# Row tiles asked for ahead of the last adjacency blocks, another order of splits in the last layer, and an output taken from PSUM

### Which function is being tuned?

```python
# layers 0 and 2
norm = ((abs(adj) or adj).sum(-1) + 1e-6) ** -0.5     # layer 0 sums abs(adj), layer 2 adj
f_hom = (adj @ ((x @ theta) * norm)) * norm
out = elu(gate * f_hom + (1 - gate) * (x @ W_h))      # gate = sigmoid(x @ W_t + b_t)
# layer 1
curr = x @ W.T; out = conv_w[0] * curr
for k in 1, 2, 3: curr = (adj / adj.sum(2)) @ curr; out += conv_w[k] * curr
out = leaky_relu(out + conv_b, 0.2)
# layer 3
out = adj @ (x @ weight) + bias
# after each
x = layernorm(x + out)
```

### Which lines change?

Three things. The second 2 MB load of the second graph's adjacency is issued later in GpSimd's program, behind a semaphore that SyncE raises once all row tiles are issued. At the head of the last layer, ScalarE and VectorE split the units of the first graph ahead of the parts and residuals beside them. At the end, side of the last pair (tiles 6 and 7) is split into two parts and added in PSUM by two matmuls with the identity, the last unit is split by VectorE in two halves, tile 4 goes through the weight before the last unit, and tiles 6 and 7 are normalised by VectorE straight from PSUM, each with its own power on GpSimd.

```diff
 
 
-UNITS_BEFORE = ((2, 2, 2, 2, 4, 4, 4, 4), (2, 2, 2, 2, 3, 3, 4, 4))
+UNITS_BEFORE = ((2, 2, 2, 2, 4, 4, 4, 4), (2, 2, 2, 2, 3, 3, 4, 5))
+
+
+ENDING = (6, 7)
 
...
         load_small = sem("load_small")
         staged = [sem(f"staged{r}") for r in range(STAGES)]
+        rows_issued = sem("rows_issued")
         reload_rows = [sem(f"reload_rows{s}") for s in range(SLOTS)]
...
                     sp.dma_start(second_weight, weights[:, FIRST]).then_inc(load_second, 16)
                     first_there(ROWS_BEHIND)
+            sp.sem_inc(rows_issued, 1)
             sp.dma_start(constants[:, D:], small[:, D:]).then_inc(load_small, 16)
...
             sp.dma_start(out[done.slot], xs[done.slot][:, :, :]).then_inc(stored, 16)
             done = STEPS[-1]
-            for u in range(PAIRS):
+            for u in range(PAIRS - 1):
                 sp.wait_ge(act_x.sem, act_x.at(done, u + 1))
                 sp.sem_inc(waits_apart, 1)
-                tiles = slice(2 * u, 2 * u + 2 if u < PAIRS - 1 else T - 1)
-                sp.dma_start(out[done.slot, :, tiles, :], xs[done.slot][:, tiles, :]).then_inc(stored, 16)
-
-            sp.wait_ge(end_normalised, 1)
-            sp.sem_inc(waits_apart, 1)
-            sp.dma_start(out[done.slot, :, T - 1, :], xs[done.slot][:, T - 1, :]).then_inc(stored, 16)
+                sp.dma_start(out[done.slot, :, 2 * u:2 * u + 2, :],
+                             xs[done.slot][:, 2 * u:2 * u + 2, :]).then_inc(stored, 16)
+            for n, t in enumerate(ENDING):
+                sp.wait_ge(end_normalised, n + 1)
+                sp.sem_inc(waits_apart, 1)
+                sp.dma_start(out[done.slot, :, t, :], xs[done.slot][:, t, :]).then_inc(stored, 16)
             sp.wait_ge(stored, 16 * (2 + PAIRS))
...
 
 
+            def out_bank_free(step, t):
+                n = step.slot * T + t
+                if n >= len(out_banks):
+                    pe.wait_ge(dve_last.sem, dve_last.at(FINAL[0], n - len(out_banks) + 1))
+
+
+            def add_side(step, t):
+                out_bank_free(step, t)
+                pe.wait_ge(act_identity.sem, 1)
+                pe.wait_ge(pool_side_lo.sem, 1)
+                b = f_buffer(FINAL[0], 0)
+                for part in (f_hi, f_lo):
+                    nc.tensor.matmul(out_bank(step, t), identity_r[:, :], part[:, b, t, :], start=part is f_hi, stop=False)
+
+
             def through_last_weight(step, t):
                 pe.wait_ge(dve_unit.sem, dve_unit.at(step, UNITS_BEFORE[step.slot][t]))
                 n = step.slot * T + t
+                begun = step.slot == 1 and t in ENDING
                 if n == 0:
                     pe.wait_ge(w_lo_made, MATRICES - 1)
                     pe.wait_ge(dve_f.sem, dve_f.at(FRONT[-1], T))
                     pe.wait_ge(dve_logit.sem, dve_logit.at(FRONT[-1], T))
                     pe.wait_ge(dve_xt.sem, dve_xt.at(FRONT[-1], PAIRS))
-                if n >= len(out_banks):
-                    pe.wait_ge(dve_last.sem, dve_last.at(FINAL[0], n - len(out_banks) + 1))
+                if not begun:
+                    out_bank_free(step, t)
                 tile = slice(t * P, (t + 1) * P)
                 parts = [(z_part, w_part, k) for k in range(K)
                          for z_part, w_part in ((xt_hi, w_hi), (xt_hi, w_lo), (xt_lo, w_hi))]
                 for n, (z_part, w_part, k) in enumerate(parts):
                     last = nc.tensor.matmul(out_bank(step, t), z_part[:, k, tile], w_part[:, k, FIRST_PLACE[LAST], :],
-                                            start=n == 0, stop=n == len(parts) - 1)
+                                            start=n == 0 and not begun, stop=n == len(parts) - 1)
                 last.then_inc(pe_x.sem, 1)
...
                 unit(two, 1, general)
                 unit(two, 2, general)
-                for t in range(T // 2):
+                for t in range(5):
                     through_last_weight(two, t)
                 unit(two, 3, general)
-                for t in range(T // 2, T):
+                for t in ENDING:
+                    add_side(two, t)
+                for t in range(5, T):
                     through_last_weight(two, t)
...
                     act.wait_ge(pe_x.sem, pe_x.at(FINAL[0], UNITS[step.slot][i][1]))
                 nc.scalar.activation(unit_of(xt_hi, step, i), unit_source(step, i), ACT.Copy).then_inc(act_unit.sem, 1)
+
+
+            def high_side():
+                act.wait_ge(identity_steps, 2)
+                nc.scalar.activation(identity_r[:, :], identity[:, :], ACT.Copy).then_inc(act_identity.sem, 1)
+                act.wait_ge(pe_unit.sem, pe_unit.at(FINAL[0], len(UNITS[0])))
+                act.wait_ge(pool_side.sem, pool_side.at(FINAL[1], PAIRS))
+                nc.scalar.activation(pair(f_hi[:, f_buffer(FINAL[0], 0)], PAIRS - 1), pair(side, PAIRS - 1),
+                                     ACT.Copy).then_inc(act_side.sem, 1)
 
...
             def normalise(step, u):
 
-                for t in (2 * u, 2 * u + 1) if (step.place, u) != (len(ORDER) - 1, PAIRS - 1) else (2 * u,):
+                for t in (2 * u, 2 * u + 1):
                     act.wait_ge(pool_shift.sem, pool_shift.at(step, u + 1))
...
             normalise(done, 1)
             exponential(done, 3)
+            unit(one, 0)
             part(two, 0)
-            unit(one, 0)
             part(two, 1)
+            unit(one, 1)
             normalise(done, 2)
             part(two, 2)
-            unit(one, 1)
+            unit(one, 2)
             normalise(done, 3)
             part(two, 3)
-            unit(one, 2)
+            unit(one, 3)
             normalise(one, 0)
-            unit(one, 3)
             normalise(one, 1)
             unit(two, 0)
             normalise(one, 2)
             unit(two, 1)
             normalise(one, 3)
             unit(two, 2)
+            high_side()
             normalise(two, 0)
             unit(two, 3)
             normalise(two, 1)
             normalise(two, 2)
-            normalise(two, 3)
 
...
                 nc.vector.tensor_tensor(unit_of(xt_lo, step, i), unit_source(step, i),
                                         unit_of(xt_hi, step, i).bitcast(F32), ALU.subtract).then_inc(dve_unit.sem, 1)
+
+
+            def last_unit(step):
+                dve.wait_ge(act_unit.sem, act_unit.at(step, 4))
+                for n, t in enumerate(ENDING):
+                    nc.vector.tensor_tensor(xt_lo[:, :, t * P:(t + 1) * P],
+                                            unit_source(step, 3)[:, :, n * P:(n + 1) * P],
+                                            xt_hi[:, :, t * P:(t + 1) * P].bitcast(F32),
+                                            ALU.subtract).then_inc(dve_unit.sem, 1)
+
+
+            def variance(step, t):
+                n = t - ENDING[0]
+                dve.wait_ge(pe_x.sem, pe_x.at(step, t + 1))
+                dve.wait_ge(dve_mean.sem, dve_mean.at(step, PAIRS - 1))
+                nc.vector.bn_stats(stats[:, n, :], out_bank(step, t)).then_inc(dve_stats.sem, 1)
+                dve.wait_ge(dve_stats.sem, dve_stats.at(step, PAIRS + n))
+                nc.vector.bn_aggr(mean_var[:, t, :], stats[:, n, :]).then_inc(dve_mean.sem, 1)
+                dve.wait_ge(dve_mean.sem, dve_mean.at(step, PAIRS + n))
+                nc.vector.tensor_scalar(rstd[:, t:t + 1], mean_var[:, t, 1:2], LN_EPS, None, ALU.add).then_inc(dve_var.sem, 1)
 
...
             done, one, two = FRONT[-1], FINAL[0], FINAL[1]
             residual(done, 2)
+            unit(one, 0)
             part(two, 0)
+            unit(one, 1)
             residual(done, 3)
-            unit(one, 0)
             part(two, 1)
-            unit(one, 1)
             part(two, 2)
+            unit(one, 2)
+            read_out(one, range(0, 2))
             part(two, 3)
-            unit(one, 2)
-            read_out(one, range(0, 4))
+            read_out(one, range(2, 4))
             unit(one, 3)
             unit(two, 0)
             read_out(one, range(4, 8))
             unit(two, 1)
             unit(two, 2)
-            read_out(two, range(0, 4))
-            unit(two, 3)
-            read_out(two, range(4, 8))
-
-            end = STEPS[-1]
-            dve.wait_ge(pool_shift.sem, pool_shift.at(end, PAIRS))
-            nc.vector.tensor_scalar(xs[end.slot][:, T - 1, :], y_buffer(end, PAIRS - 1)[:, 1, :], rstd[:, T - 1:T],
-                                    shift[:, T - 1:T], ALU.mult, ALU.add).then_inc(end_normalised, 1)
+            read_out(two, range(0, 5))
+            last_unit(two)
+            read_out(two, range(5, 6))
+            for t in ENDING:
+                variance(two, t)
+            for n, t in enumerate(ENDING):
+                dve.wait_ge(pool_rstd.sem, pool_rstd.at(two, PAIRS + n))
+                nc.vector.tensor_scalar(xs[two.slot][:, t, :], out_bank(two, t), mean_var[:, t, 0:1], rstd[:, t:t + 1],
```

(24 more changed lines are left out.)

### Where does the old version spend its time?

The page is one execution under the profiler, slowest core; times in us unless marked ns, Lnnn a source line. Parts: engine busy times, 40 slices in busy tenths (PEclk is TensorE's granted clock), DMA queues, the critical chain, the costliest instruction groups (busy, mean ns, idle before and its releaser), DMA issues.

```text
span 318.3 us, 5768 instructions; the slowest of 8 cores (315.5 to 318.3 us)
## 1 busy us (share of the span) xinstructions
PE 293.1 (92%) x2116; PEld 274.9 (86%) x2116; DVE 215.7 (68%) x473; ACT 168.2 (53%) x359; POOL 123.4 (39%) x214
## 2 busy tenths in 40 slices
PE   2699898979989899999999999999999999989990
PEld 1588797868979899999999999989998998878990
DVE  0679289768997775368764437684797569964463
ACT  2679759787666342124532202497269873643332
POOL 0243627226648500015840001435133423866633
PEclk9999999999999999999999999999999999999996
DMA  7999999981000000000000000000000000000032
GB/s 154 279 349 321 307 309 332 309 275 63 2 1 2 0 2 0 2 0 2 1 2 0 2 0 2 0 2 2 2 0 3 0 0 3 0 0 2 16 151 100
DMA packets 6845, 23.85 MB, mean 75 GB/s; under 512 B 672, under 2 KB 1056, under 8 KB 6560
## 3 DMA queue, kind: packets, MB, share of 16 engines
q1 hardware_dynamic: 4608, 15.08, 15.4%
q0 software_dynamic: 2208, 8.39, 8.6%
HBM read 21.37 MB, written 2.10 MB: 74 GB/s over the span
## 4 chain that ended last, share of the span: by engine, by line
PE 56%; DVE 17%; DMA 12%; issue 5%; POOL 4%; ACT 3%; SPq 1%; DVEq 0%; POOLq 0%; ACTq 0%
PE product_ps L561 33%; DMA stage_adj<-in_adj_rows 8%; PE x_ps L494 6%; PE product_ps L611 6%; DMA adj<-in_adj_t 4%; DVE y L1083 2%; PE product_ps L494 2%; DVE mixed L1050 2%; DVE y L1079 2%; PE logit_ps L508 2%; PE product_ps L508 2%; PE turn_ps L451 2%; DVE xt_lo L971 2%; PE x_ps L631 1%; DVE stats L1097 1%
## 5 line engine op out<-in xcount | busy, mean ns | idle before, releaser
L561 PE MATMUL product_ps<-f_hi,adj 128*128 128x256 f32 x640 | 158.0, 287 | 3.0 <-DVE side L1029 1.1
L561 PE MATMUL product_ps<-f_lo,adj 128*128 128x256 f32 x640 | 155.1, 283 | 0.0
L561 PEld LDWEIGHTS product_ps<-f_hi,adj 128*128 128x128 f32 x640 | 122.6, 192 | 4.9 <-DVE side L1029 1.5
L561 PEld LDWEIGHTS product_ps<-f_lo,adj 128*128 128x128 f32 x640 | 122.8, 192 | 0.0
L1231 POOL TENSOR_SCALAR rstd<-mean_var 128x2 f32<-128x2 f32 x32 | 8.6, 268 | 129.8 <-DVE mean_var L1102 129.0
L785 ACT ACTIVATE x<-y,shift,rstd 128x256 f32<-128x256 f32 x63 | 34.4, 593 | 43.9 <-POOL shift L1237 43.9
L685 ACT ACTIVATE xt_hi<-turn_ps 128x512 fp32r<-128x512 f32 x24 | 14.0, 594 | 42.6 <-PE turn_ps L451 42.6
L1015 DVE SCALAR_TENSOR_TENSOR f_lo<-product_ps,norms,f_hi 128x256 fp32r<-128x256 f32 x40 | 19.2, 480 | 25.4 <-ACT f_hi L873 25.1
L873 ACT ACTIVATE f_hi<-product_ps,norms 128x256 fp32r<-128x256 f32 x32 | 14.5, 471 | 34.9 <-PE product_ps L561 34.9
L1029 DVE SCALAR_TENSOR_TENSOR side<-product_ps,norms,side 128x256 f32<-128x256 f32 x48 | 22.6, 475 | 9.7 <-PE product_ps L561 9.7
L494 PE MATMUL x_ps<-w_hi,xt_hi 128*128 128x512 f32 (+1 forms) x64 | 24.5, 383 | 4.0 <-DVE w_lo L1108 3.8
(11 more groups left out here) (126 smaller groups left out, 598.4 us busy)
## 6 DMA issues: line engine op xcount, KB each, us to landing
stage_adj<-in_adj_rows SPq DMA_DIRECT2D x16, 512.0 KB, 11.2
adj<-in_adj_t POOLq DMA_DIRECT2D x8, 512.0 KB, 10.0
adj<-in_adj_t POOLq DMA_DIRECT2D x2, 2048.0 KB, 18.3
x<-in_x SPq DMA_DIRECT2D x4, 512.0 KB, 7.6
stage_adj<-in_weights SPq DMA_DIRECT2D x1, 1024.0 KB, 6.4
out<-x SPq DMA_DIRECT2D x1, 1024.0 KB, 3.9
out<-x SPq DMA_DIRECT2D x3, 256.0 KB, 2.9
gate<-in_weights SPq DMA_DIRECT2D x1, 512.0 KB, 7.7
```

What stands on the lines that cost most here:

```text
L561: last = nc.tensor.matmul(product_bank(step, stage, t), block, f, start=(m == 0 and part is f_hi), stop=(m == T - 1 and part is f_lo))
```

### What were the times without the change?

| | |
|---|---|
| time, median of 3 runs | 320.96 us (320.57 to 321.19) |
| the profiled execution's own time | 320.19 us |
| its span (slowest core; cores 315.5 to 318.3) | 318.3 us |
| TensorE busy | 293.1 us (92%) |
| VectorE, ScalarE, GpSimd busy | 215.7, 168.2, 123.4 us |
| TensorE busy from 54 to 68 us | 11.45 of 14.00 us |
| TensorE busy from 102 to 275 us | 171.45 of 173.00 us |
| DMA share from 38 to 54 and from 54 to 68 us | 1.00 and 1.03 |
| ScalarE's waits for row tiles (degrees, L714) | 6.2 us |
| adjacency loads of 2 MB, issue to landing | 18.3 us median of 2 |

### What was expected?

The prediction took TensorE, busy nearly throughout, as the bound up to the last unit, and the chain to the last store behind it. Gains of 1.4 + 1.1 + 0.8 = 3.3 us gave 317.7 us, range 315.8 to 319.4.

### Faster or slower?

The edit saved 1.1% of the run time.

| | before | changed |
|---|---|---|
| time, median | 320.76 us (320.45 to 321.19, 4 runs) | 316.91 us (316.57 to 317.86, 4 runs) |
| ratio to before | | 0.9889, 95% interval 0.9870 to 0.9908 |
| spans of the cores | 315.5 to 318.3 us | 312.6 to 315.2 us |

The trace gives the change in three pieces, one for each place where the diff acts, and two of the three carry it.

A forecast was written before the change was run, and what follows sets the result against it.

The forecast's parts named there:

- The head of the last layer: In front of the last layer's weights: the new order splits the first graph's second unit before the weights are wanted; gain 1.4 us.
- The later adjacency load: Second graph's row tiles: requesting the adjacency's second half later lands them sooner and shrinks ScalarE's 6.2 us of waits; gain 0.8 us.
- a queue that serves one load after the other: Second graph's adjacency halves: if the queue serves one after the other, the later request changes little.
- one that shares: Second graph's adjacency halves: if both share the queue, the row tiles land sooner and ScalarE's 6.2 us of waits shrink.
- The end: Behind the last unit: the last store goes out about 1.1 us earlier relative to TensorE's finish; gain 1.1 us.
- The way to a slower end: Second graph's products: the later half lands after TensorE wants its fifth block, costing more than gained; about 322 us; slower 0.06.

### Why was the prediction right in its sum and wrong in one step?

The time of 316.91 us lies inside the range of 315.8 to 319.4, and 3.85 us of gain stand against 3.3 forecast. The main cause of the measured gain is two waits in front of TensorE's work that were taken away, each worth about 1.7 us: ScalarE's wait for the second graph's last row tiles, and TensorE's wait for the first split units of the last layer. With the later adjacency load alone the kernel took 319.06 us and with the new order of splits alone 319.12 us, against 320.82 us.

**The head of the last layer, forecast 1.4 us: right.** The prediction read a wait of 1.4 us at TensorE and said that the unit waited for had long been complete, with its split queued behind other work on ScalarE and VectorE. With the order alone changed the wait was gone, 1.6 us less passed up to the last weights on every core, and the time fell by 1.7 us (1.0 to 2.8 us by the interval). The residual that moved back made nothing wait. A new wait of 0.4 us at the last unit's split came with that order alone; in the changed kernel it is not there. TensorE was busy for 171.45 of 173 us ahead of this place and, in the changed kernel, without a gap from there to 308 us, so the gain went through to the last unit undiminished.

**The later adjacency load, forecast 0.8 us: the direction was right, the term was half its size.** It measured 1.7 us by itself. The prediction weighed two cases, a queue that serves one load after the other (nothing) and one that shares (the row tiles come sooner), and took something between. The runs showed that the row tiles gain although the halves follow one another for the most part. With the load alone moved, the last row tile landed after 6.75 us instead of 10.7 (medians of the cores), and the delayed half landed when it had landed before, 66.7 to 70.1 us against 67.5 to 70.3. Before, GpSimd's queue went on into the second half while the row tiles were under way: from 56 to 61 us the row tiles' queue moved 0.55 to 0.75 MB on the eight cores, and with the later request 0.80 to 1.29 MB. A bound on the size could have been had from the trace before: on the slowest core ScalarE was busy for only 10.96 of the 14 us from 54 to 68 us, so up to 3 us of waits stood there, ahead of a TensorE that was to be nearly fully busy for the next 200 us. With the load alone moved, the stretch from the degrees of row tile 3 to those of tile 7 shrank from 12.5 to 10.8 us (medians), which is the 1.7 us.

**The end, forecast 1.1 us: wrong.** The step that failed is "the last store goes out about 1.1 us earlier relative to TensorE's finish", taken as time saved. The work did end 1.0 us earlier: 6.26 us from the last unit to the last normalisation instead of 8.0, less the 0.72 us of tile 4 that moved ahead of it. What the prediction left out is that the last stores do not come forward with the work. Before, the third pair's store of 256 KB was issued 1.5 us ahead of the next one; now 0.44 us. From the last normalisation to the end 2.85 us became 4.0 (medians of the cores), and with the new end alone the kernel took 321.14 us, no less than before (ratio 1.0000, interval 0.9979 to 1.0021). With the third pair's store left out, 3.4 us remained of the 4.0: its 256 KB account for about half of the 1.1 us. The other half stayed when that store was issued by ScalarE (3.8 us) and when the last two were made one (3.9 us), so neither SyncE's queue nor the number of stores accounts for it.

For that half the traces point to a load of 16 KB of the program's own instructions, which stands at the end of every core and takes 0.9 to 1.25 us in both kernels. Before, it began 0.7 to 2.2 us ahead of the end of the last normalisation, and on seven of eight cores it was over when the last two stores went out. The shorter work did not bring it forward: in the changed kernel it began between 0.1 us ahead of that end and 0.85 us behind it, among the stores, and the span ended 2.5 to 3.1 us behind the load. No run moved the load by itself, so this cause is read from the traces and not shown by an experiment.

**The way to a slower end** was a late half that lands after TensorE wants it. It did not come about: that half landed no later than before, and TensorE shows no wait for it.

The errors of +1.1 us at the end and -0.9 us at the row tiles cancelled for the most part. That the sum came closer than its terms is luck.

### What carries over to other kernels?

When two loads share the transfer engines, order the requests by when their data is wanted: here a 2 MB load asked for 6 us earlier landed no sooner and delayed the small loads that gated the next stage. Bound such a gain by the idle time of the engine that waits in that stretch, not by one wait. And a shorter chain to the last output is worth only what the stores behind it leave: read the time from the issue of the last large store to the end first, because it may be set by the stores, or by a load of instructions among them, and not by the work in front of them.

### What was not expected of the hardware?

From the issue of the third pair's store to the end of the span it took 4.1 to 4.5 us before and 4.0 to 4.7 us in the changed kernel, although the work between was 1 us shorter. In the changed kernel the issue of a 128 KB store took 0.87 to 1.50 us on six cores, with another issued 0.44 or 0.48 us ahead of it in the same queue, and 0.36 to 0.42 us on the other two. Those two ended no sooner: on core 0 the data moved at about 300 GB/s until 313.0 us, and a thin rest at 25 GB/s followed until 314.2 us. The DMA view of that core from 311.8 to 315.1 us in 40 slices (busy tenths, then GB/s):

```profile
DMA  9999898999999760000000000000000000000000
GB/s 372 348 372 372 298 298 286 335 360 323 298 335 360 273 162 0 25 25 25 25 25 12 25 25 25 25 25 25 25 12 0 0 0 0 0 0 0 0 0 0
```

A busy share below a tenth at 25 GB/s, where all 16 engines together had moved some 330, looks like one engine working off its part alone. Ahead of it stands the load of instructions, on core 0 from 311.67 to 312.55 us (DMA view of that core from 311.6 to 312.6 us: packets, MB, share of 16 engines, which for one packet of 0.88 us is one engine):

```profile
q8 instruction: 1, 0.02, 5.5%
```

The times fit the engine of this load being the late one. On all six cores with a long issue, that issue ended 0.36 to 0.37 us behind the end of the load, about the length of an issue that is not held up. On the two others the last packet of the stores ended 1.73 us behind the load; with the third pair's store left out it ended 1.06 to 1.07 us behind it on the three cores without a long issue, earlier by about what one engine's share of that store takes (8 packets of 2 KB at 0.085 us, 0.7 us). The trace does not name the transfer engine of a packet, and why the load begins when it does no run here shows.
